# Another order of VectorE's operations in the steps of a graph attention layer

**Profile.** The page is one execution under the profiler, slowest core; times in us unless marked ns, Lnnn a source line. Parts: engine busy times, 40 slices in busy tenths (PEclk is TensorE's granted clock), DMA queues, the critical chain, the costliest instruction groups (busy, mean ns, idle before and its releaser), DMA issues.

```text
span 1940.4 us, 67119 instructions
## 1 busy us (share of the span) xinstructions
PE 1500.7 (77%) x22132; PEld 1171.0 (60%) x22133; DVE 1335.5 (69%) x2923; ACT 392.6 (20%) x1103; POOL 806.1 (42%) x774
## 2 busy tenths in 40 slices
PE   4465669857777777787528884599999999999776
PEld 2354533246666666666416663478888888888723
DVE  8766655378888888878888787556666666666602
ACT  0255520011111111111211111122222222222200
POOL 0000000057777777777200000456666666666200
PEclk8655569979999999989859997799999999999987
DMA  1000024235444454444203331553333333333310
GB/s 32 5 0 0 0 100 166 89 78 108 107 106 105 110 109 107 109 101 108 55 2 110 103 101 32 191 207 86 83 84 84 85 85 84 83 85 85 127 22 11
DMA packets 206641, 162.16 MB, mean 84 GB/s; under 512 B 121105, under 2 KB 192154, under 8 KB 204557
## 3 DMA queue, kind: packets, MB, share of 16 engines
q1 hardware_dynamic: 143437, 78.47, 13.9%
q0 software_dynamic: 24288, 37.90, 8.9%
q10 hardware_dynamic: 38880, 45.34, 8.7%
HBM read 123.73 MB, written 36.91 MB: 83 GB/s over the span
## 4 chain that ended last, share of the span: by engine, by line
PE 48%; DVE 14%; issue 6%; DMA 4%; SPq 3%; ACT 2%; DVEq 1%; ACTq 0%
PE ps L549 14%; PE ps L852 10%; PE ps L538 5%; PE ps L788 5%; PE ps L874 3%; PE ps L563 3%; DVE adj L1285 3%; PE ps L820 3%; SPq L311 3%; PE ps L727 2%; DMA adj<-in_edge_attr_dram 2%; DMA low<-step_ids 1%; DVE adj L1295 1%; DVE adj L1404 1%; DVE adj L1400 1%
## 5 line engine op out<-in xcount | busy, mean ns | idle before, releaser
L482 POOL DMA_INDIRECT adj<-xl_table,idx x363 | 411.8, 1135 | 518.2 <-DMA idx<-srcI 399.4
L482 POOL DMA_INDIRECT adj<-a_table,idx x396 | 389.8, 984 | 484.9 <-DMA a_table<-adj 293.9
L549 PEld LDWEIGHTS ps<-low,adj 128*128 128x128 bf16 x12768 | 443.6, 99 | 89.7 <-issue 53.4
L549 PE MATMUL ps<-low,adj 128*128 128x64 bf16 x12768 | 476.1, 194 | 25.5 <-issue 14.8
L1285 DVE TENSOR_TENSOR adj<-low,adj 128x512 bf16<-128x512 f16 x1072 | 422.8, 416 | 19.8 <-DMA low<-step_ids 19.7
L538 PE MATMUL ps<-low 128*128 x3192 | 409.1, 207 | 0.0
L538 PEld LDWEIGHTS ps<-low 128*128 128x128 bf16 x3192 | 288.7, 99 | 5.3
L852 PE MATMUL ps<-low 128*128 128x128 f32 x1056 | 255.9, 324 | 1.7 <-ACT low L1019 1.7
L1499 DVE TENSOR_TENSOR low<-ps,adj 128x384 f32<-128x384 f32 x132 | 73.6, 557 | 197.2 <-PE ps L820 197.2
L852 PEld LDWEIGHTS ps<-low 128*128 128x128 f32 x1056 | 157.9, 188 | 26.4 <-issue 2.2
L659 PE MATMUL ps<-low 128*128 128x128 bf16 x768 | 108.9, 295 | 83.3 <-issue 59.6
(11 more groups left out here) (307 smaller groups left out, 1717.4 us busy)
## 6 DMA issues: line engine op xcount, KB each, us to landing
low<-step_ids ACTq DMA_DIRECT2D x237, 160.0 KB
xl_rows<-adj SPq DMA_DIRECT2D x132, 128.0 KB
adj<-xl_rows SPq DMA_DIRECT2D x132, 128.0 KB, 2.0
adjacency<-adj SPq DMA_DIRECT2D x8, 2048.0 KB, 7.7
adj<-adjacency SPq DMA_DIRECT2D x8, 2048.0 KB, 10.3
adj<-in_edge_attr_dram SPq DMA_DIRECT2D x540, 8.0 KB
low<-step_ids ACTq DMA_DIRECT2D x33, 192.0 KB
adj<-a_table,idx POOLq DMA_INDIRECT x396
```

The source lines that it names most:

```text
L482: pool.indirect_dma_start(dst(r, j), None, table[:, :], bass.IndirectOffsetOnAxis(idx[u][:, r * G + j:r * G + j + 1], 0)) \
L549: last = pe.matmul(kv[s % SLOTS][:, C:2 * C], ohS[s % SLOTS][:, b, :], table(part, b), start=b == 0 and part == 0, stop=b == NB - 1 and pa ...
```

**Timings so far.**

| what | value |
|---|---|
| time, median of 3 runs | 1944.69 us (1938.7 to 2443.0) |
| profiled execution, its time | 1942.13 us |
| its span | 1940.4 us |
| busy over the span: PE / DVE / POOL / ACT | 77% / 69% / 42% / 20% |
| window 440 to 940 us (second layer's steps): sums L1354 | 124, so 4.03 us per step |
| window 640 to 740 us, busy of 100 us: PE / DVE / POOL / ACT | 78.11 / 85.77 / 78.65 / 11.86 us |
| granted TensorE clock in that window | 1.00 of full speed |
| chain that ended last, whole span | PE 48%, DVE 14%, issue 6%, DMA 4%, SyncE's queue 3%, ACT 2% |

**Computes.**

```python
xl = (x @ W_l.T + b_l).reshape(N, H, C)          # N = 2048, H = C = 8
xr = (x @ W_r.T + b_r).reshape(N, H, C)
e = (edge_attr @ W_e.T).reshape(-1, H, C)
m = jax.nn.leaky_relu(xl[src] + xr[dst] + e, LEAKY_SLOPE)
logits = jnp.einsum('ehc,hc->eh', m, att[0])
...
ex = jnp.exp(logits - mx[dst])
alpha = ex / (denom[dst] + SOFTMAX_EPS)
agg = jax.ops.segment_sum(alpha[:, :, None] * xl[src], dst, num_segments=N)
```

**Change tried.** In a step of the second layer VectorE runs the same operations in another order. Before: sum per head of the step before, sum of both sides, `ohS` part 0, `ohT`, `ohS` part 1, (`ohX` part), leaky ReLU, `ohS` part 2, product with `att`, `ohS` part 3, (`ohX` part). After: sum of both sides, `ohS` parts 0 and 1, (`ohX` part), `ohT`, (`ohX` part), leaky ReLU, sum per head of the step before, `ohS` part 2, product with `att`, `ohS` part 3. The product with `att` now also waits for the sum per head.

```diff
             def step1(q, s, i):
-                if not first(q):
-                    logits(q - 1)
+                late = {TWICE - 2: (0, 1), TWICE - 1: (2, 3)}.get(s, ())
                 done(v, "l1_ga", q)
...
                 marks(0)
+                marks(1)
+                for k in late[0:1]:
+                    onehot_X(q + TWICE - s, TWICE, i, k)
                 onehot_T("l1", q + 2, (s + 2) % GS, i + (s + 2) // GS, ("l1_ga",), idb[(s + 2) % GS][:, P:P + EC])
-                marks(1)
-                late = {TWICE - 2: (0, 1), TWICE - 1: (2, 3)}.get(s, ())
-                for k in late[0:1]:
+                for k in late[1:2]:
                     onehot_X(q + TWICE - s, TWICE, i, k)
                 done(v, "l1_z", q)
                 v.scalar_tensor_tensor(out=lky[:, :], in0=prod[:, :], scalar=0.2, in1=prod[:, :],
                                        op0=ALU.mult, op1=ALU.max).then_inc(S("l1_lky"), 1)
+                if not first(q):
+                    logits(q - 1)
                 marks(2)
                 done(v, "l1_lky", q)
+                done(v, "l1_lg", q - 1)
                 v.tensor_tensor(split(wgt[:, :], C), split(lky[:, :], C),
...
                 marks(3)
-                for k in late[1:2]:
-                    onehot_X(q + TWICE - s, TWICE, i, k)
```

**Effect.** Faster: a run takes 0.7% less time than it did.

| | before | after |
|---|---|---|
| median | 1940.43 us | 1929.2 us (1921.63 to 1930.01, 8 runs) |
| ratio, 95% interval | | 0.993 (0.9911 to 0.9948) |
| span of the profiled execution | 1940.4 us | 1927.2 us |
| first to last sum of both sides in the second layer (415.72 to 942.59; 416.20 to 928.31) | 526.9 us | 512.1 us |
| VectorE's wait for the near rows before that sum, 440 to 930 us | 75.5 us | 66.6 us |

A forecast was written before the change was run, and what follows sets the result against it. Cycles were taken as bound by TensorE's wait for edge attributes and VectorE's for near rows, the fourth step needing the extra one-hot. From 1944.7 us, 20 us was subtracted: 1925 us, 8 times in 10 between 1895 and 1945.

The forecast's parts named there:

- the wait for edge attributes: Second layer, TensorE: named as one of two things that bound a cycle, 27.0 us over 29 waits.
- TensorE's idle time as the gain: Second layer's fourth step: TensorE can use only its 11.7 us idle for the extra one-hot, about 0.4 us per cycle.
- some relief: Second layer: knock-on relief beside the idle time, putting the gain at 0.4 to 0.6 us per cycle, 13 to 20 us.
- shorter gathers become waiting for a free slot: GpSimd, second layer: most of 58 us from shorter held gathers becomes waiting for a slot; 0 to 10 us counted.
- The sum per head in mid step: VectorE, second layer: delays what follows by 0.33 us; in half the steps adds 22 us, giving 1967 us.

**Why the forecast of 1925 us came out, and where its steps were off.**

**The main cause.** The last part of the extra one-hot set when TensorE could do the 48 extra matmuls of the fourth step, and these set when VectorE's next sum could start. Making that part earlier shortens VectorE's way to it, from the sum of the first step that makes parts of this one-hot, from 7.01 to 5.63 us, and the undisturbed cycle of four steps from 15.8 to about 15.1 us. It gives only half of the 1.4 us because TensorE, with its own work and the wait for edge attributes, now comes to these matmuls mostly 0.6 to 1.3 us after their input is ready. With only this part moved, and the long run and the sum per head left where they were, the kernel took 1934.73 us against 1946.54 us, ratio 0.9943, though VectorE then waited 13.2 us for gathers; with all of the new order but this, it took 1953.54 us, ratio 1.0039. The change measured 0.993.

**The time.** 1925 us was forecast, from 1895 to 1945, most likely within 2%. Measured were 1929.2 us, ratio 0.993. The forecast began at a median of 1944.7 us; the same kernel's median over more runs is 1940.43 us, so the forecast gain was 20 us and the measured one 11 us by the medians, 13 us by the spans. That the time came within 4 us is in part luck: the start was 4 us too high, the gain per cycle too small, and a loss of some 10 us was not in the sum.

**TensorE's idle time as the gain: right in place, wrong in size.** The forecast took that TensorE can win only the 11.7 us that it stood idle for the extra one-hot, 0.4 us per cycle, 0.6 with some relief. The undisturbed cycle became 0.7 us shorter. A wait that is seen is only what is left after earlier waits of the same engine. TensorE came late to it because it had waited for attributes shortly before. With the attribute loads issued first in the kernel before, the wait for `ohX` (the extra one-hot) was 43.7 us, nearly four times as much, and the time was 1938.16 us. What bounded the undisturbed cycles was VectorE's row of operations from the sum of the first step that makes `ohX` to its last part, 7.01 us without a pause, and the 2.3 us from there to the next sum. Making the row shorter helps whatever TensorE waited for on the way, until TensorE is late for other reasons.

**Where the rest went: a step that was missing.** 32 cycles with 0.7 us each would be 22 us. TensorE waits for edge attributes in nearly each cycle, about 1 us, and in some cycles its clock then falls to half for about 3 us in the fourth step (in one of them the granted clock was 0.51 from 709 to 712 us). The forecast named the wait but put no loss of clock into its sum. Such a cycle lasts 17 us in both kernels: the new order gives it nothing. There were six before and nine after. By the difference to their undisturbed cycles they cost 6 x 1.2 = 7 us before and 9 x 1.9 = 17 us after, so about 10 of the 22 us were given back; the spans show 13 us. With the attribute loads issued first on top of the change there was no such cycle, the clock was 1.00 from 440 to 900 us, and the time was 1908.23 us against 1946.54 us. The Trainium skill, "TensorE: Matmul & The Clock Gate", section "HAM oscillation — how this bites in real kernels", describes a kernel in which waits for DMA bring the clock down again and again; these traces agree in kind: the clock was 0.93 to 1.00 in stretches of 100 us of the kernels before and after, with the waits, and 1.00 in each without them.

That the late attributes bring the fall is shown by issuing their loads earlier, which ended it in both kernels. An idle time of this length is not enough by itself: in the kernel before with the loads first, TensorE waited 1.4 us for the extra one-hot in each cycle, at a clock of 1.00. What picks the cycles is open: the wait for attributes was 0.94 us in one that fell and 1.56 us in one that did not. So it is also open whether nine and not six is the change's doing or the course of one execution.

**GpSimd: right in size, but it had no time to spare.** The change also breaks up VectorE's long run of operations with two SBUF operands, during which one gather per cycle took 2.71 us. The forecast took that shorter gathers become waiting for a free slot, since GpSimd runs a ring of four slots ahead, and counted 0 to 10 us for them. The held gather went from 2.71 to 1.72 us, the gathers' busy time in the second layer from 411.8 to 384.5 us, and GpSimd's wait for a slot's write-out rose from 10.2 to 24.2 us, mostly around the long cycles. In the kernel before VectorE waited for no gather. But eleven gathers (mean 1135 ns) with 0.30 us between them filled the cycle of 15.8 us, and with only the one-hot earlier VectorE began to wait for them. Breaking the run without the earlier one-hot brought no gain (ratio 1.0039), but there two gathers per cycle were held and all together took 421.7 us, so this run can't say what shorter gathers are worth. The Trainium skill, "SBUF — State Buffer", section "🔬 SBUF: two separate sides", says that a VectorE operation with two SBUF inputs and a GpSimd operation that reads SBUF exclude each other on a shared pair of ports, which the one that starts first keeps for the whole instruction; the held gathers of 2.71 us fit this, other gathers in the same kind of run took 0.95 us, and no run here shows the ports themselves. How much this part of the change gives together with the earlier one-hot isn't settled: with the one-hot alone VectorE waited 13.2 us for gathers, with the whole change 0.3 us, and the undisturbed cycle was 15.35 us in the one trace and 15.12 us in the other, but the ratios, 0.9943 and 0.993, cannot be told apart.

**The sum per head in mid step: right in kind, small.** The forecast named 22 us as the strongest way to slower, by delaying what stands behind it by 0.33 us in half of the steps. It showed only in the kernel in which the last part of `ohX` stayed at the end of its step: 0.3 us per cycle, and 1953.54 against 1946.54 us. In the change itself the last part of `ohX` lies ahead of the sum per head that stands in its own step, and the path to it holds one sum per head, as before.

**What to carry to other kernels.**

When an engine waits twice in a cycle, the second wait in the profile is what the first one left of it: size a change by what it takes from the uninterrupted chain of the releasing engine (here 1.4 of 7.01 us of VectorE) and by how early the waiter could then start (here 0.7 us earlier), not by the waiter's idle time. Put the operation that another engine's longest piece of work waits for first, and fillers behind it. And once a chain is shortened, look at which loop closes next; here it was four small loads queued behind SyncE's wait for a slot's rows and its write, and issuing them first raised the gain of the same reorder from 11 to 30 us by the medians.

**What was not expected of the hardware.**

Some gathers were held until VectorE's run of operations with two SBUF operands had ended, and others were not. In the trace of before the gather at 713.15 ended at 715.86, 0.89 us after the sum per head (one operand) had started at 714.97. But the gather at 709.30 took 0.95 us though VectorE was in such a run from 709.03 to 711.37. The 30 gathers of over 1.5 us before, from 440 us on, ended 0.89 to 0.91 us after a sum per head had started. What makes one gather wait and not the other can't be read from these rows. The row of the gather at 709.30 in GpSimd's timeline:

```profile
709.30 0.95 POOL L482 DMA_INDIRECT adj<-xl_table,idx  x1 [0.30 <-issue]
```

The clock fell in the middle of a layer in which TensorE was busy for 80% of each 100 us. About 3 us at half clock, with the wait ahead of them, make a cycle of after 1.9 us longer.
